# An audio tower on eight cores: other copies of queries and keys, scores masked on TensorE, a last row over six banks

### Which function is being tuned?

```python
power = fft.real ** 2 + fft.imag ** 2                     # windowed frames of 100 samples, 250 frames a clip
log_energies = jnp.log(power @ mel_filters.T + 1e-06)     # 40 mels
h = (log_energies @ dct.T) @ w_proj + b_proj              # 250 x 192 a clip
# attention, 12 heads of 16
x = layernorm(h)
q, k, v = heads(x @ wq.T + bq), heads(x @ wk.T + bk), heads(x @ wv.T + bv)
logits = jnp.where(causal, q @ k.T / 4, finfo.min)
h = h + (softmax(logits) @ v) @ wo.T
# feed-forward on codes: F = 768
q8 = clip(round(layernorm(h) / 0.02), -128, 127)
g_in = clip(round((q8 @ W1.T + b1) * M1) - 10, -128, 127)
h = h + ((lut[g_in + 128] + 120) @ W2.T) * 1e-4 + b2
```

### What does the change do?

- Of each group of four heads, four slots a side go to DRAM instead of six; the first part is stored as soon as ScalarE has written it. The head's four rows of a slot lie side by side there (the columns of `mel_qk` are permuted, and the bias is permuted with a matmul on `turner`), so that a load's descriptor is 4 x 250 bf16 = 2000 bytes; five of the six slots a side come from two loads each.
- GpSimd writes the rows of -1 in the keys.
- The causal mask is added to the scores by a third matmul; VectorE then takes the maxima of three blocks of 125 with one `tensor_reduce` a head, and one small maximum a group joins two of them.
- The two `busy` matmuls ahead of each group of heads are dropped; `fill` runs 16 + 35 times (before: 13 + 44).
- In the last row the six chunks of hidden units go to six places in four banks, the heads of the second half are turned into another bank, and the result is made and stored in two halves.
- The ticks of front, heads, softmax and back have a table each.

```diff
+KEPT_FIRST = (slice(0, 2, 1), slice(0, 3, 2))
+KEPT_REST = (slice(2, 4, 1), slice(1, 4, 2))
+COPIES = (((0, 3, 0), (1, 3, 3)), ((0, 4, 0), (1, 2, 4)))
...
             def keep_parts(G):
...
-                sp.wait_ge(part2_ready, G + 1)
                 if r:
                     sp.wait_ge(copies_in[(r - 1) % 2][g], GROUP_LOADS * ((r - 1) // 2 + 1))
...
+                sp.wait_ge(part0_ready, G + 1)
+                for side in range(2):
+                    sp.dma_start(parts_kept[g][side, KEPT_FIRST[side]].rearrange("s p n -> p s n"),
+                                 parts[g][side * 64:(side + 1) * 64, 0:1, :].to_broadcast([64, 2, NT])
+                                 ).then_inc(parts_out[g], 16)
+                sp.wait_ge(part2_ready, G + 1)
+                for side in range(2):
+                    sp.dma_start(parts_kept[g][side, KEPT_REST[side]].rearrange("s p n -> p s n"),
+                                 parts[g][side * 64:(side + 1) * 64, 1:3, :]
+                                 ).then_inc(parts_out[g], 16)
             def bring_copies(G):
...
+                    for first, count, at in COPIES[side]:
+                        sp.dma_start(
+                            dst[at * HD:(at + count) * HD, g * GROUP:(g + 1) * GROUP, :].rearrange(
+                                "p h n -> p (h n)"),
+                            parts_kept[g][side, first:first + count].rearrange(
+                                "s (d h) n -> (s d) (h n)", h=GROUP)).then_inc(copies_in[p][g], 16)
...
             def scores(n):
...
+                if h % GROUP == 0:
+                    pe.wait_ge(copies_in[p][h // GROUP], GROUP_LOADS * (r // 2 + 1))
                 if n >= 2:
                     pe.wait_ge(max_ready, n - 1)
-                if h % GROUP == 0:
-                    if r:
-                        for _ in range(2):
-                            mm(score_ps[:, n % 2, :], busy[:, 0:128], busy[:], start=True, stop=True)
-                    pe.wait_ge(copies_in[p][h // GROUP], GROUP_LOADS * (r // 2 + 1))
...
+                own = bank[:, 0:4 * TB].rearrange("p (half two k) -> p half two k", half=2, two=2)[:, :, 0]
+                mm(own, later_keys_t[:, 0:TB], ident_b[0:TB, 0:TB].unsqueeze(1).to_broadcast(
+                    [TB, BLOCKS, TB]), start=False, stop=True, skip_group_check=True).then_inc(scores_done, 1)
...
             def maxima(n):
...
-                    last = v.tensor_tensor_reduce(
-                        bank[:, keys_of], bank[:, keys_of], later_keys[:, NT - width:NT], 1.0,
-                        2 * MASKED, ALU.add, ALU.max, peak[G % 2][:, j, b:b + 1])
-                last.then_inc(max_ready, 1)
+                v.tensor_reduce(peak[G % 2][:, j, :],
+                                score_ps[0:TB, n % 2, 0:TRI].rearrange("p (s k) -> p s k", k=TB),
+                                AX, ALU.max).then_inc(max_ready, 1)
+                if j == GROUP - 1:
+                    dve.wait_ge(max_ready, n + 1)
+                    v.tensor_tensor(peak[G % 2][:, :, 1], peak[G % 2][:, :, 1],
+                                    peak[G % 2][:, :, 2], ALU.max).then_inc(peak_ready, 1)
...
+        hidden = [(score_ps, 0, 0), (score_ps, 0, NT), (score_ps, 1, 0), (score_ps, 1, NT),
+                  (logits_ps, 0, 0), (logits_ps, 1, 0)]
...
+        def heads_turned(r, b):
+            return front_ps if r == LAST and b else mix_ps
...
             def ffn1(r, pair):
...
                 if pair == 0:
                     pe.wait_ge(codes_t_ready, r + 1)
+                    if r == LAST:
+                        pe.wait_ge(max_ready, ROWS * HEADS)
+                elif r == LAST:
+                    pe.wait_ge(exp_done, ROWS * HEADS)
                 elif pair == 1:
                     pe.wait_ge(above_dve, 2 * r + 1)
...
             def result_keep(r):
...
+                if r == LAST:
+                    for b, done in enumerate((result_half, result_ready)):
+                        dve.wait_ge(ffn2_done, BLOCKS * r + b + 1)
+                        v.scalar_tensor_tensor(result[:, r, b], back_ps[0:TB, 1 - b, b * D:(b + 1) * D],
+                                               tab[0:TB, 3:4], hid1_base[:, b, :],
+                                               ALU.mult, ALU.add).then_inc(done, 1)
+                    return
...
-                last = v.memset(keys[p][KQ_ROWS:SHIFT_ROWS, :, :], -1.0)
...
+                v.memset(keys[p][KQ_ROWS:SHIFT_ROWS, :, :], -1.0).then_inc(keys_minus, 1)
```

More of the change, by code:

```diff
@@ L76 @@
 TICKS = 4
[L77 to L83, removed]
+FRONT_AT = (-1, 48, 94, 147, 194, 243, 292, 340)
+EMBED_AT = (0, 5, 10, 32, 44, 62, 72, 76)
+ROW_AT = (0, 47, 95, 147, 195, 249, 295, 340)
+SOFT_AT = (1, 53, 103, 150, 198, 254, 301, 347)
+BACK_AT = (-8, 42, 95, 146, 196, 246, 297, 348)
+PE_SPECTRUM = 0
+PE_MEL = 7
+PE_EMBED = 15
 PE_QKV = 19
 PE_TURN = 21
-PE_PROJECT = (24, 30, 42)
@@ L87 @@
[L87 to L101, removed]
+PE_PROJECT = (24, 36, 43)
+PE_VALUES = (61, 51)
+PE_SCORES = 73
+PE_SHIFT = 91
+PE_LOGITS = 107
+PE_MIX = 124
+PE_BACK = (168, 172)
+PE_TURN2 = 176
+PE_OUT = (183, 182)
+PE_CODES = 205
+PE_FFN1 = (213, 219, 225)
+PE_FFN2 = (237, 243)
+PE_LOOKUP = 56
@@ L102 @@
+ACT_POWER = 2
+ACT_LOG = 8
 ACT_HID = 19
-ACT_PART0 = (26, 30, 42)
-ACT_PART1 = (28, 44, 44)
+ACT_VALUES = 61
+ACT_PART0 = (26, 37, 44)
+ACT_PART1 = (30, 44, 56)
 ACT_SHIFT = 92
[L106 to L143, removed]
+ACT_EXP = 109
+ACT_RAW = 124
+ACT_MIXED = 176
+ACT_SIGNS = (218, 234)
@@ new lines @@
+ACT_TABLES = 98
+DVE_STATS = 1
+DVE_NORM = 12
+DVE_MAXIMA = 66
+DVE_DIVIDE = (161, 164)
+DVE_ATTN = 176
+DVE_STATS2 = 180
+DVE_ROUND = 189
+DVE_CODES = 201
+DVE_STEPS = 205
+DVE_STEP = 221
+DVE_RESULT = 233
+DVE_QKV = 14
+DVE_LOOKUP = 19
+DVE_BASE = 50
+POOL_ROOT = 12
+POOL_LEFT = (20, 33, 48)
+POOL_PART2 = (29, 40, 62)
+POOL_SPLIT = 80
+POOL_ROOT2 = 181
+POOL_BASE = 226
+SP_STORE = (19, 29, 61)
+SP_LOAD = (43, 61, 67)
+SP_RESULT = 311
+FILL_FIRST = 16
+FILL_AT = (58, 60, 62, 96, 98, 99, 106, 107, 111, 112, 114, 118, 118, 119, 120, 120, 535, 543,
+    546, 546, 547, 549, 549, 551, 553, 554, 555, 556, 568, 570, 576, 577, 579, 581, 583)
@@ L146, in rows_due, with tick_of, heads_due @@
+END = 670
 def rows_due(t, first, at=ROW_AT):
     return [r for r in range(ROWS) if at[r] + first == t]
[L151 to L159, removed]
+def tick_of(head, first, at=ROW_AT):
+    return at[head // HEADS] + TICKS * (head % HEADS) + first
+def heads_due(t, first, at=ROW_AT):
+    return [n for n in range(ROWS * HEADS) if tick_of(n, first, at) == t]
@@ L162, in shift_head, with groups_due @@
+def groups_due(t, first, at=ROW_AT):
+    return [n // GROUP for n in heads_due(t, first, at) if n % GROUP == 0]
 def shift_head(group):
[L164 to L167, removed]
+    tick = tick_of(group * GROUP, PE_SHIFT, SOFT_AT)
+    before = [n for n in range(ROWS * HEADS) if tick_of(n, PE_LOGITS, SOFT_AT) < tick]
     return len(before) if before else -1
@@ L293, in audio_tower @@
         val = [sb(f"val{p}", [TB, BLOCKS, HEADS, VW]) for p in range(3)]
-        peak = [sb(f"peak{p}", [TB, GROUP, BLOCKS]) for p in range(2)]
+        peak = [sb(f"peak{p}", [TB, GROUP, PARTS]) for p in range(2)]
         shift_left = sb("shift_left", [TB, BLOCKS, GROUP])
@@ L415, in audio_tower, with hidden_at, codes_wide @@
         rest_out = sem("rest_out")
-        GROUP_STORES = 16 * (1 + len(Q_SLOTS) + len(K_SLOTS))
-        GROUP_LOADS = 16 * 2
+        LAST = ROWS - 1
+        STORES = ROWS + 1
+        hidden = [(score_ps, 0, 0), (score_ps, 0, NT), (score_ps, 1, 0), (score_ps, 1, NT),
+                  (logits_ps, 0, 0), (logits_ps, 1, 0)]
+        def hidden_at(r, j):
+            tile, bank, col = hidden[j] if r == LAST else (back_ps, 1, (j % 2) * NT)
+            return tile[:, bank, col:col + NT]
+        def codes_wide(r):
+            return (front_ps[0:DC, :] if r == LAST else back_ps[0:DC, 1, :]).bitcast(BF16)
+        def heads_turned(r, b):
+            return front_ps if r == LAST and b else mix_ps
+        GROUP_STORES = 16 * 4
+        GROUP_LOADS = 16 * 4
         HEIGHTS = 1 + 2 * (CODES - 1)
@@ L468, in keep_parts @@
                 r, g = divmod(G, GROUPS)
-                kept = parts_kept[g]
-                sp.wait_ge(part2_ready, G + 1)
                 if r:
                     sp.wait_ge(copies_in[(r - 1) % 2][g], GROUP_LOADS * ((r - 1) // 2 + 1))
[L473 to L480, removed]
+                sp.wait_ge(part0_ready, G + 1)
[8 more added lines that the diff above has]
+                                 ).then_inc(parts_out[g], 16)
             def bring_copies(G):
                 r, g = divmod(G, GROUPS)
-                p, half = r % 2, 128 // 2
+                p = r % 2
                 sp.wait_ge(parts_out[g], GROUP_STORES * (r + 1))
@@ L489, in bring_copies @@
                 for side, dst in enumerate((queries[p], keys[p])):
[L490 to L498 removed]
+                    for first, count, at in COPIES[side]:
```

(90 more changed lines are left out.)

108 lines of the change are left out of this document (56 added, 52 removed).

### What does the profiler show before the change?

One profiled execution on the slowest core, in us unless ns is written; L12 is line 12 of the kernel. 1 busy time (PEld: TensorE's weight loads), 2 busy tenths in 40 slices (PEclk: granted clock), 3 DMA queues, 4 the chain that ended last, 5 costly groups with the idle time before them and its releaser, 6 DMA issues. The chain is left out here.

```text
span 232.7 us, 4946 instructions; the slowest of 8 cores (228.5 to 232.7 us)
## 1 busy us (share of the span) xinstructions
PE 193.4 (83%) x1569; PEld 142.0 (61%) x1569; DVE 139.9 (60%) x605; ACT 113.8 (49%) x282; POOL 75.7 (33%) x211
## 2 busy tenths in 40 slices
PE   7899988759698897889798889989989998878750
PEld 2347755637566665767577667768867766756330
DVE  5671975555226666857675875977777594433610
ACT  2115536455435376564656656666665455623020
POOL 4022512351240155236325621743642133300300
PEclk9967999995758999999999999999999999979985
DMA  5685265645646544552564447356643610000101
GB/s 81 106 222 134 68 160 99 142 123 81 147 102 148 83 113 115 104 129 69 135 127 143 123 102 170 79 139 131 168 116 89 166 37 1 15 22 3 33 0 41
DMA packets 38873, 23.64 MB, mean 102 GB/s; under 512 B 28871, under 2 KB 38524, under 8 KB 38844
## 3 DMA queue, kind: packets, MB, share of 16 engines
q1 hardware_dynamic: 37922, 22.94, 41.9%
q10 hardware_dynamic: 922, 0.34, 1.2%
HBM read 12.37 MB, written 10.75 MB: 99 GB/s over the span
## 5 line engine op out<-in xcount | busy, mean ns | idle before, releaser
L1283 DVE CUSTOM_DVE_ANT_0 score_ps<-score_ps,later_keys 125x125 f32<-125x125 f32 x192 | 63.4, 377 | 40.0 <-PE score_ps L646 38.9
L988 ACT ACTIVATE probs<-logits_ps 125x375 f32<-125x375 f32 x96 | 44.9, 486 | 29.2 <-PE logits_ps L685 23.8
L1085 POOL TENSOR_TENSOR left<-whole,parts 128x250 f32<-128x250 f32 x24 | 16.8, 700 | 53.6 <-ACT parts L952 53.6
L645 PE MATMUL score_ps<-keys,queries 96*125 96x250 bf16 x96 | 28.4, 296 | 6.4 <-DMA keys<-parts_kept 5.8
L681 PE MATMUL logits_ps<-later_keys_t,ident_b 125*125 125x250 bf16 x96 | 28.4, 296 | 5.9 <-ACT probs L988 4.6
L683 PE MATMUL logits_ps<-queries,keys 99*125 99x250 bf16 x96 | 27.6, 287 | 0.0
L1283 DVE DVE_READ_ACCUMULATOR2_ANT peak<- 125x1 f32 x192 | 27.1, 141 | 0.0
L645 PEld LDWEIGHTS score_ps<-keys,queries 96*125 96x125 bf16 x96 | 13.7, 143 | 15.6 <-DMA keys<-parts_kept 4.9
L685 PE MATMUL logits_ps<-queries,keys 99*125 99x125 bf16 x96 | 21.8, 227 | 0.0
L646 PE MATMUL score_ps<-keys,queries 96*125 96x125 bf16 x96 | 21.8, 228 | 0.0
L681 PEld LDWEIGHTS logits_ps<-later_keys_t,ident_b 125*125 125x125 bf16 x96 | 13.9, 144 | 10.9 <-ACT probs L988 7.0
(11 more groups left out here) (137 smaller groups left out, 377.8 us busy)
## 6 DMA issues: line engine op xcount, KB each, us to landing
parts_kept<-parts SPq DMA_DIRECT2D x96, 62.5 KB, 3.3
queries<-parts_kept SPq DMA_DIRECT2D x24, 187.5 KB, 3.1
keys<-parts_kept SPq DMA_DIRECT2D x24, 187.5 KB, 4.0
parts_kept<-parts SPq DMA_DIRECT2D x24, 125.0 KB, 3.1
out<-result SPq DMA_DIRECT2D x8, 187.5 KB
w_i<-in_w_t SPq DMA_DIRECT2D x2, 576.0 KB, 9.1
frames<-in_frames SPq DMA_DIRECT2D x8, 97.7 KB
queries<-shift_rows ACTq DMA_DIRECT2D x24, 5.9 KB
```

Source lines behind the costliest of these rows:

```text
L645: mm(bank[:, TB:TRI], q_rows[:, TB:NT], k_rows, start=True, stop=True)
L988: nc.scalar.activation(probs[G % 2][:, j, :], logits_ps[0:TB, m % 2, 0:TRI], ACT.Exp, scale=HD ** -0.5).then_inc(exp_done, 1)
L1085: v.tensor_tensor(left[G % 2][:], whole[G % 2][:], parts[g][:, 0, :], ALU.subtract).then_inc(left_ready, 1)
L1283: last = v.tensor_tensor_reduce(bank[:, keys_of], bank[:, keys_of], later_keys[:, NT - width:NT], 1.0, 2 * MASKED, ALU.add, ALU.max, peak[ ...
```

### How long did it take before?

| what | value |
|---|---|
| time, median of 3 runs | 233.96 us (232.15 to 236.23) |
| profiled execution, own time | 234.6 us |
| its span on the slowest core (core 3) | 232.7 us (cores 228.5 to 232.7) |
| busy: PE, PEld | 193.4 us (83%), 142.0 us (61%) |
| busy: DVE, ACT, POOL | 139.9 us (60%), 113.8 us (49%), 75.7 us (33%) |
| granted TensorE clock, 40 to 64 us and 64 to 88 us | 0.81 and 0.84 |
| granted TensorE clock, 88 to 184 us | 1.00 |
| PE busy in 88 to 184 us | 85.4 of 96 us |
| DMA | 38873 packets, 23.64 MB, of which 28871 packets are under 512 B |

### What did the forecast say?

The prediction took TensorE to pace the kernel, busy 85 of 96 us from 88 to 184 us. Its terms, -1.5 + 1 - 4 - 3 = -7.5 us, gave 226.5 us, with 218 to 234 us in 8 cases of 10.

### What happened to the run time?

The edit saved 4.2% of the run time.

The changed kernel takes 224.26 us (median; 221.51 to 226.16), the kernel before 235.48 us (232.15 to 236.54) beside it. The ratio is 0.958, 95% interval 0.951 to 0.965: 4.2% faster. The ratio leaves disturbed executions out, so it is not exactly the quotient of the medians. The profiled execution took 219.44 us; its cores span 209.5 to 216.3 us (before: 228.5 to 232.7 us). It is the quickest recorded of the changed kernel, so the two traces differ by more (slowest cores: 7%) than the times do. At the same mean granted clock, 0.94 to 0.96, a core spans 227.9 us with the kernel before (median over the executions beside the experiments) and 215.0 us with the changed one (median over all its executions).

A forecast was written before the change was run, and what follows sets the result against it.

The forecast's parts named there:

- Start, -4 us for shorter copies: At the start, TensorE waits for copies of queries and keys; fewer, longer packets and an earlier first store save 4 us.
- Half as many packets: In the copies of queries and keys: half as many and longer packets, part of the 4 us saved at the start.
- Masks against fills, +1 us: On TensorE, 96 added masks of 250 columns cost about 9 us, 42 dropped fills of 512 columns return 8 us.
- Lighter VectorE, -1.5 us: In the heads' maxima, one pass of 375 columns replaces two; scores no longer waiting for a free bank save 1.5 us.
- End, -3 us: In the last row, hidden units over six banks save 2 us; turned heads in a second bank and halved result another.
- The strongest rival: On TensorE, masks cost their full 9 us, dropped fills return nothing, the clock falls: about 240 us; slower given chance 0.09.

### Why the prediction came out right in its time and wrong in its sum

The prediction was 226.5 us (218 to 234), as a sum of -4 us at the start (shorter copies), -3 us at the end (last row over six banks), -1.5 us from a lighter VectorE and +1 us on TensorE (96 masks of 9 us against 42 dropped fills of 8 us). The time, 224.26 us, lies inside, and the direction and the size of the gain were right. The sum was not, and that the time fell so near it is in good part luck: the new operations in the old order took 0.981 (0.976 to 0.987) of the time of the kernel before, about 4.4 us less where the sum had 7.5 us, and the rest of the gain came from the order of stages, which has no term in the sum.

**The main cause is the order, and the sum has no term for it.** The kernel before, given nothing but the new tick tables and fill places, took 0.950 (0.940 to 0.959) of its time: as much as the whole change with 0.958 (0.951 to 0.965). A matmul that waits for ScalarE holds up what stands behind it in TensorE's queue. In 72 us of steady rows at full clock, five such waits (probabilities, raw mixed heads, signs, turned heads, projections) summed to 7.3 us before; the new tables alone left 0.9 us of them, and with new small waits beside them TensorE's idle time fell from 8.1 to 5.2 us. In rows (clips) 2 to 5 on the same core, 48 heads, TensorE's busy time stayed (71.1 and 70.5 us) and its idle time fell from 11.2 to 5.2 us, which is nearly all of the way from 82.3 to 75.7 us. The prediction rightly named TensorE as the pace, but went over to counting its work; the 11 us in which it did not work in 88 to 184 us were in its first sentence and were not priced. Which of the moved stages returned how much was not tried one by one.

**Start, -4 us for shorter copies: right in size, partly wrong in place.** With the copies of before put back alone, the changed kernel rose from 0.958 to 0.983 (0.971 to 0.994) of the old time, by 2.5% or about 6 us. It did not show in the first two rows alone (34.6 instead of 32.6 us): rows 2 to 5 took 78.3 instead of 75.8 us and the last two 46.2 instead of 44.0 us, since in the new order the copies come late in later rows too; part of this is a lower granted clock on five cores (0.92 to 0.98 in rows 2 to 5), as the three at 1.00 took 76.2 to 77.0 us. Half as many packets was too much: they fell from 38873 to 25304, and 16967 of these are still under 512 B. The six slots of a side come from two loads, three and three for the queries, four and two for the keys. The Trainium skill's "DMA: Bandwidth & Descriptors", Specifications, gives 512 B as the least transfer for line rate; by that the 500-byte pieces were below it and the 2000-byte loads are above. The trace agrees in part: the loads of keys landed 4.0 us after issue before and 3.1 us after (medians on the slowest cores), those of queries 3.1 us in both.

**Masks against fills, +1 us: both sides were mis-sized, because both were counted at their full columns.** The prediction took 8 us for the 42 dropped fills. Put back alone they cost 0.9%, about 2 us: most of them lay in TensorE's idle time. It took 9 us for the 96 masks. Masks and maxima put back on VectorE made the kernel faster, 0.934 (0.925 to 0.943) against 0.958, so moving the mask to TensorE loses time in sum, about 2%; in 48 heads at full clock it cost 1.8 us (75.8 for 74.0 us). The Trainium skill's "TensorE: Matmul & The Clock Gate", Back-to-back issue gap, gives N / 2.4 + 2.5 ns as the gap of isolated matmuls at the higher clock; for 250 columns that is an estimate of 107 ns. The trace of before agrees: such matmuls start 0.11 us apart (150.68 and 150.79 us). At that spacing 48 masks are about 5 us, of which 1.8 us came through.

**Lighter VectorE, -1.5 us:** not measured by itself. The maxima take 543 ns a head, and VectorE's busy time fell from 139.9 to 122.6 us; it was idle in front of scores before and after. What was measured is this term together with the masks that bring it, and the two were the loss of about 2% above.

**End, -3 us: right for the operations, mostly given back by the order.** With the change's operations in the old order the stretch from the last exponential to the end took 22.8 us instead of 25.6. In the changed kernel it takes 24.6 us. Its slowest core has ten filler matmuls among the last row's feed-forward matmuls, 3.1 us in its chain, where the old order had four (1.0 us), and a granted clock of 0.51 for 3.3 us of it; the kernel without those ten was not run.

**The strongest rival, 240 us by masks at full cost and a falling clock,** had a true half: the fills did lie in gaps and cost little, and the masks were a loss. It missed that reordering closed more gaps than the masks took, and that the masks did not come at full cost either. Of its 240 us, 9 us for the masks instead of 1 us give 234.5 us; the other 5.5 us, for the clock, were worked out from no row, and in rows 2 to 5 the changed kernel held 1.00 on every core.

### What carries over to other kernels?

When the pacing engine is busy 89% of the time with a fixed list of work, look first at its in-order queue: each wait on another engine that recurs in every row is time that a later place in the queue can return, without an instruction changed (here 5.0% of the time). Price each part of a change on its own against the same order, since parts cancel: here copies (-2.5%) and masks (about +2%) nearly did. A filler matmul is free only where the engine would have waited; in the last row ten of them took 3.1 us of the slowest core's chain, and at the start eight of them kept a core at the higher clock.

### What was not expected of the hardware?

In the changed kernel the cores drew apart at the start: first scores came between 32.4 and 40.9 us (before: 33.4 to 36.3). Four of the cores ran at a granted clock of 0.50 to 0.67 between 10 and 30 us, although TensorE was then busy up to 9.98 of 10 us. Two of them had waited 2.0 and 2.6 us for frames at 10 us; the other two had only a gap of 0.63 us, which the four cores that stayed at 0.83 or more had as well. The kernel before had matmuls on a constant tile in these gaps (its core 1 ran at 0.86 from 10 to 20 us and at 1.00 from 20 to 30 us), and eight such fills put back held that core at 1.00 until 30 us. Since the slowest core sets the time, part of what the order gained (medians of the cores' spans in the traced executions: 230.5 to 212.8 us) did not reach it (slowest cores: 232.7 to 216.3 us).
